# Scores and maxima in two strips of 64 rows, and one key tile of scores and value products in turn

## The chip, the cores and the metric

The kernel is one program on one core of a Trainium2 chip. The metric is device time in microseconds of a whole launch. Five engines run side by side: TensorE (matmuls, and the weight loads ahead of them), VectorE, ScalarE, GpSimd and the sync engine, which here only issues DMAs. They meet at semaphores. TensorE writes its results to banks of PSUM, and VectorE and ScalarE take them from there.

## What is computed

One decoder layer for 16 sequences of 256 tokens of width 128, with a context of 1601 keys of width 64 for each. It has three stages, each followed by a layer norm over the residual sum: a selective scan, cross attention, and a mixture of eight experts of which each token uses one. The change is in the cross attention:

```python
qh = (q @ Wq + bq).reshape(B, LQ, HEADS, D_K).transpose(0, 2, 1, 3)   # 16 heads of 8
kh = (k @ Wk + bk).reshape(B, LKV, HEADS, D_K).transpose(0, 2, 1, 3)
vh = (v @ Wv + bv).reshape(B, LKV, HEADS, D_K).transpose(0, 2, 1, 3)
scores = einsum('bhqd,bhkd->bhqk', qh, kh) * scale
attn = softmax(scores, axis=-1)
out = einsum('bhqk,bhkd->bhqd', attn, vh)
concat = out.transpose(0, 2, 1, 3).reshape(B, LQ, D_MODEL)
return concat @ Wo + bo
```

## The kernel before

The attention stage takes one sequence ("batch") after another, 16 in all, in a loop that every engine has for itself. In a batch the 16 heads stand in four groups `g` of four heads, and the 1601 keys in 13 tiles of 128 (`KT`), the last with 65. A step is one key tile of one group: `STEPS` = 52 a batch. The loop body is written out in 26 turns `t` of two steps.

Keys and queries are float32 split into a high and a low part, so that products of float32r matmuls are exact enough. `stack` holds for each group, on partitions, three blocks of 32 rows (4 heads x 8 dimensions): high keys with high queries, low keys with high queries, high keys with low queries. `qblk` holds the queries again, once for each head, with the rows of other heads set to zero by the mask `own`. A matmul over the 96 rows (`SR`) therefore gives the scores of one head.

Three kinds of matmuls use these:

- The maxima ("units", `unit`, line 1381): the queries as weights, a quarter of the keys (400 or 402 columns) streamed, to `ps_m`, which has three buffers of one bank. VectorE (`reduce`, line 1565) takes the maximum over each. A group has 32 units (4 heads x 2 query tiles x 4 quarters), a batch 128. They run `AHEAD` = 45 units ahead of the scores; `units_at` spreads them over the steps by a list of costs. A unit waits until the reduce three units back is done.
- The scores (line 1433): a key tile as weights, two heads with 256 queries each streamed (512 columns), over 97 rows, of which the last adds the negative maximum of each query (row `SR` of `qblk`, sent there by `fill_row` from `negT`, against ones in `stack`). They go to `ps_s`, three buffers of one bank. ScalarE takes the exponent to `pT` (line 1521). Each step has two such halves. A half waits until the exponent three halves back is done.
- The value products (`attend`, line 1393): for one step, four heads, the values as weights (32 columns, each head in its own 32 columns of the array), and `pT` streamed, summed in `ps_o` over the 13 key tiles. They run two steps behind the scores.

Everything else of TensorE in the loop (transposes of the context, projections of keys, queries and values, the output projection, router logits) goes through one bank, `ps_x`, in 27 "rounds" a batch: `ROUNDS` says after which step a round comes. Each round waits until the one before it is drained, by ScalarE or by VectorE.

A turn of TensorE is in order: the four score halves, each followed by one unit; the round of the first step, if there is one; the value products of two earlier steps; the units that are left; the round of the second step. ScalarE has the four exponents, then the drain of the first step, the copy of a finished `ps_o`, and the drain of the second. VectorE has the first four reduces, the drain of the first step, the other reduces, the drain of the second, and small steps of the layer norm and the routing.

The sync queue refills `stack` for the next batch (`fill_stack`, four DMAs a group) and sends the row of maxima. GpSimd splits keys (`split_keys`, `split`), fills `qblk` (`spread_q`) and adds the bias to the values (`spread_v`). Ahead of the loop the first batch is prepared, and the first 45 units run with nothing else on TensorE.

## Time and profile before

| | before |
|---|---|
| median of 3 runs | 2290.32 us (2285.32 to 2290.91) |
| the profiled execution | 2285.05 us, span 2280.9 us |
| mean granted TensorE clock | 0.929 |
| TensorE matmuls, weight loads | 1988.5 us (87%), 1375.4 us (60%) |
| VectorE, ScalarE, GpSimd | 1799.8 us (79%), 1347.5 us (59%), 877.0 us (38%) |

The span goes from the first to the last instruction. Busy times of engines overlap; a busy TensorE is not TensorE at its peak, since the end of a matmul is modelled and includes its way through the array. The granted clock is a share of 2.4 GHz: 1.00 is 2.4 and 0.50 is 1.2 GHz. The scan takes about the first 515 us, the attention stage lasts from there to about 2050 us, and the experts take the rest.

### The profile page before, as it was taken

To read this page: it belongs to the slowest core of one execution; us is meant where nothing else is said; L and a number is where in the kernel's file an instruction comes from. 1 tells how busy PE (TensorE), PEld (TensorE's weight loads), DVE (VectorE), ACT (ScalarE), POOL (GpSimd) and SP (SyncE) were. 2 spreads that over 40 slices of the span, in tenths; PEclk is the share of its full clock that TensorE was granted. 3 is DMA by queue.
4 is the path that set the end of the run, shared out by engine and by line. 5 is a ranking of instruction groups with operands and counts; after the bars stand their busy time and mean duration, and the time that the engine had idled before them with its cause. 6 is when DMAs were issued, how large, how long until landed. Compare 5 with 4: busy or idle time off the path is not lost. (4 is left out here: it accounts for less than half of the span.)

```text
span 2280.9 us, 49691 instructions
## 1 busy us (share of the span) xinstructions
PE 1988.5 (87%) x13882; PEld 1375.4 (60%) x13883; DVE 1799.8 (79%) x3954; ACT 1347.5 (59%) x2667; POOL 877.0 (38%) x1324
## 2 busy tenths in 40 slices
PE   3566656665999999999999999999999999995997
PEld 2454545453666666666666666666666666663665
DVE  6999999987787777877877878778777787774554
ACT  3554444441666666666666666666666666662554
POOL 3555555564143244333432433334323343341222
PEclk8878787775999999999999999999999999995999
DMA  6400000003111121110211121202111112122100
GB/s 232 182 1 0 0 0 1 0 0 72 22 40 41 26 53 32 35 38 22 53 32 35 40 45 31 42 22 53 32 35 38 37 38 43 24 53 51 28 26 21
DMA packets 67877, 89.74 MB, mean 39 GB/s; under 512 B 41279, under 2 KB 54092, under 8 KB 67838
## 3 DMA queue, kind: packets, MB, share of 16 engines
q1 hardware_dynamic: 65502, 84.93, 15.6%
q0 software_dynamic: 2336, 4.35, 0.6%
q8 instruction: 17, 0.28, 0.1%
q14 instruction: 22, 0.18, 0.0%
HBM read 19.16 MB, written 21.71 MB: 18 GB/s over the span
## 5 line engine op out<-in xcount | busy, mean ns | idle before, releaser
L1570 DVE TENSOR_REDUCE mx<-ps_m 128x1 f32<-128x400 f32 (+1 forms) x2093 | 1076.2, 566 | 320.0 <-PE ps_m L1390 317.9
L1521 ACT ACTIVATE pT<-ps_s 128x512 f32<-128x512 f32 (+1 forms) x1664 | 862.0, 601 | 339.2 <-PE ps_s L1433 301.0
L1390 PE MATMUL ps_m<-stack,qblk 96*128 96x400 f32 (+1 forms) x2093 | 766.0, 375 | 12.8 <-DVE mx L1570 5.1
L1433 PE MATMUL ps_s<-qblk,stack 97*128 97x512 f32 (+1 forms) x1664 | 687.8, 413 | 12.5 <-ACT pT L1521 12.4
L1390 PEld LDWEIGHTS ps_m<-stack,qblk 96*128 96x128 f32 x2093 | 395.5, 191 | 210.6 <-DVE mx L1570 160.4
L1402 PE MATMUL ps_o<-pT,V 128*32 128x256 f32 (+1 forms) x6672 | 447.1, 385 | 0.0
L1433 PEld LDWEIGHTS ps_s<-qblk,stack 97*128 97x128 f32 (+1 forms) x1664 | 308.7, 186 | 128.5 <-ACT pT L1521 70.6
L1262 POOL TENSOR_TENSOR qblk<-stack,own 96x1024 fp32r<-96x1024 f32 x68 | 128.8, 1894 | 429.4 <-DMA stack<-parts 224.5
L1402 PEld LDWEIGHTS ps_o<-pT,V 128*32 128x32 f32 (+1 forms) x6672 | 174.3, 109 | 153.5 <-ACT pT L1521 52.4
L1255 POOL TENSOR_TENSOR parts<-kq,unit_col 128x1601 fp32r<-128x1601 f32 (+1 forms) x32 | 55.4, 1731 | 392.1 <-ACT kq L1473 390.9
L376 POOL TENSOR_TENSOR dB<-du,b_sb 128x1024 f32<-128x1024 f32 x56 | 172.7, 3084 | 74.0 <-ACT b_sb L574 65.8
L1272 POOL TENSOR_TENSOR V<-vn,bv 128x32 f32<-128x32 f32 (+1 forms) x884 | 188.1, 250 | 10.6 <-POOL qblk L1262 7.4
L447 PE MATMUL ps_y<-hC,ident 128*128 128x256 f32 x512 | 166.0, 486 | 10.6 <-DVE y L776 5.5
L854 DVE TENSOR_TENSOR_SCAN h<-dA,dB 128x1024 f32<-128x1024 f32 x64 | 172.0, 2688 | 0.8 <-ACT dA L581 0.7
L447 PEld LDWEIGHTS ps_y<-hC,ident 128*128 128x128 f32 x512 | 124.0, 251 | 38.4 <-DVE y L776 7.1
L386 POOL TENSOR_TENSOR hC<-h,c_sb 128x1024 f32<-128x1024 f32 x32 | 85.5, 2673 | 145.4 <-DVE h L854 83.0
L440 PE MATMUL ps_c<-bc,pick 128*128 128x256 f32 x256 | 52.3, 333 | 88.7 <-DVE hC L863 78.4
L581 ACT ACTIVATE dA<-delta,a_neg 128x255 f32<-128x255 f32 x256 | 108.5, 498 | 21.8 <-DVE h L854 16.2
L1809 POOL DMA_INDIRECT out_dram<-out_rows,idt x39 | 38.3, 983 | 167.6 <-DVE out_rows L2026 159.7
L440 PEld LDWEIGHTS ps_c<-bc,pick 128*128 128x128 f32 x256 | 41.2, 224 | 98.7 <-DVE hC L863 87.0
L574 ACT ACTIVATE b_sb<-ps_b 128x1024 f32<-128x1024 f32 x64 | 64.9, 1014 | 48.6 <-PE ps_b L440 48.6
L157 POOL DMA_INDIRECT x_slots<-xsc,slot x34 | 34.1, 1002 | 113.6 <-DVE slot L145 102.3
(312 smaller groups left out, 2191.4 us busy)
## 6 DMA issues: line engine op xcount, KB each, us to landing
stack<-parts SPq DMA_DIRECT2D x136, 232.1 KB, 3.4
x_slots<-zero SPq DMA_DIRECT2D x32, 516.0 KB, 15.6
stack<-parts SPq DMA_DIRECT2D x68, 200.1 KB, 2.7
keys<-in_ctx_dram SPq DMA_DIRECT2D x18, 384.0 KB
w<-in_L_ffn_w_dram SPq DMA_DIRECT2D x8, 512.0 KB, 7.3
xt<-x_slots SPq DMA_DIRECT2D x40, 64.5 KB, 1.8
stack<-parts SPq DMA_DIRECT2D x68, 32.0 KB, 2.3
w<-in_L_ffn_w_dram SPq DMA_DIRECT2D x8, 256.0 KB, 4.6
```

The costliest lines, as they stand in the source:

```text
L376: pool.tensor_tensor(out=dB[:, c % 2, :, :], in0=du[:, :].unsqueeze(1).to_broadcast([P, CH, L]), in1=b_sb[:, c % 2, :, :], op=ALU.mult).th ...
L440: last = pe.matmul(ps[:, n, :], pick[:, c * CH + n, :], bc[:, par, s, :], start=True, stop=True)
L447: last = pe.matmul(ps_y[:, 0:L], ident[:, :], hC[:, hc_buf(c), n, :], start=(c == 0 and n == 0), stop=(c == NCH - 1 and n == CH - 1))
L581: last = act.activation(dA[:, c % 2, n, 1:], delta[:, 1:], ACT.Exp, scale=a_neg[:, k:k + 1])
L854: dve.tensor_tensor_scan(flat(h[:, c % 2, :, :]), flat(dA[:, c % 2, :, :]), flat(dB[:, c % 2, :, :]), 0.0, ALU.mult, ALU.add).then_inc(S[" ...
L1262: pool.tensor_tensor(out=qblk[0:SR, g, :, :], in0=stack[0:SR, g, LK:].bitcast(F32).unsqueeze(1).to_broadcast([SR, HG, L]), in1=own[:, :, : ...
L1272: pool.tensor_tensor(out=V[0:p, t, heads, 0:DK], in0=vn[0:p, t, cols].rearrange("p (h d) -> p h d", d=DK), in1=b_v[0:p], op=ALU.add).then_ ...
L1390: pe.matmul(ps_m[:, m_buf(w), 0:cols], qblk[0:SR, g, head, P * tile:P * tile + P], stack[0:SR, g, k0:k0 + cols], start=True, stop=True).th ...
L1402: last = pe.matmul(ps_o[32 * h:32 * h + 32, g % 2, :], V[0:r, kt, HG * g + h, :], pT[0:r, s % (2 * PAIRED), h, :], start=(kt == 0), stop=( ...
L1433: pe.matmul(ps_s[0:r, half % 3, :, :], stack[0:SR + 1, g, P * kt:P * kt + r], qblk[0:SR + 1, g, 2 * i:2 * i + 2, :], start=True, stop=True ...
L1521: act.activation(pT[0:r, step % (2 * PAIRED), 2 * i:2 * i + 2, :], ps_s[0:r, half % 3, :, :], ACT.Exp, scale=DK ** -0.5).then_inc(S["exps" ...
L1570: dve.reduce_max(mx[:, par, u // 4, quarter:quarter + 1], ps_m[:, m_buf(w), 0:QUARTER[quarter][1]], AX.X).then_inc(S["reduced"], 1)
```

## The change

`SR` rows are laid out in two strips. Strip 0 is rows 0 to 63, strip 1 rows 64 to 127, and each holds two heads of the group: three blocks of 16 rows (`SROWS` = 48) and, in the row after them, the maxima. Rows 49 to 63 are not used; a memset fills rows 32 to 63 with ones ahead of the first fill, and `own` gives zero there. A score matmul now runs over the 49 rows of its strip, a unit over the 48 rows of its strip, and the two of a pair, one in each strip, stand next to each other. `unit_of` orders the units so that two in a row are of different strips. The pair has one wait, for the buffer of its second matmul. `fill_stack` has eight DMAs of 16 rows a group instead of four of 32, `fill_row` has two instead of one.

The turn of TensorE has a new order. First step: the two scores, all pairs of units but the last (none, one or two), the first step's round, the value products of one step. Second step: the two scores, the last pair of units, the value products of the other step, the second step's round. Of the 26 turns, 13 have three pairs of units, 12 have two and one has one. `AHEAD` is 46.

```diff
-AHEAD = UNITS + 13
+AHEAD = UNITS + 14
-SR = 3 * 32
+STRIP, SROWS = 64, 48
+SR = STRIP + SROWS
+ROW_IN = 2 * 16
-def units_at(s):
-
-    return [AHEAD + v for v in range(BUNITS * sum(COST[:s]) // sum(COST), BUNITS * sum(COST[:s + 1]) // sum(COST))]
+def units_at(t):
+
+
+    upto = lambda n: BUNITS // 2 * sum(COST[:n]) // sum(COST)
+    return [AHEAD + v for v in range(2 * upto(2 * t), 2 * upto(2 * t + 2))]
+
+
+def unit_of(w):
+
+
+    u = w % UNITS
+    strip, v = u % 2, u // 2
+    return w // UNITS % G4, strip, 2 * strip + v // 8, v // 4 % 2, v % 4
...
-                rows = slice(32 * g, 32 * g + 32)
-                sp.dma_start(stack_w[0:32, g, 0:LK], k_hi[rows, :].bitcast(F32)).then_inc(stack_in[g], 16)
...
+                for strip in range(2):
+                    rows = slice(32 * g + 16 * strip, 32 * g + 16 * strip + 16)
+                    first, second, third = (slice(STRIP * strip + 16 * n, STRIP * strip + 16 * n + 16) for n in range(3))
+                    sp.dma_start(stack_w[first, g, 0:LK], k_hi[rows, :].bitcast(F32)).then_inc(stack_in[g], 16)
+                    sp.dma_start(stack_w[first, g, LK:], q_hi[rows, :].bitcast(F32)).then_inc(stack_in[g], 16)
+                    sp.dma_start(stack_w[second, g, :], parts[rows, 0:LK + L].bitcast(F32)).then_inc(stack_in[g], 16)
+                    sp.dma_start(stack_w[third, g, :], parts[rows, LK + L:].bitcast(F32)).then_inc(stack_in[g], 16)
...
         def _(pool):
-            pool.memset(own[:, :, :], 0.0).then_inc(S["own_done"], 1)
+            pool.memset(stack[32:STRIP, :, :].bitcast(F32), 1.0).then_inc(S["gap_done"], 1)
+            pool.wait_ge(S["gap_done"], 1)
+            pool.memset(own3[:, :, :, :], 0.0).then_inc(S["own_done"], 1)
...
+            def units(w, b):
+
+                if w % UNITS == 0:
                     pe.wait_ge(S["qblk_ready"], b * G4 + w // UNITS + 1)
-
-                pe.wait_ge(S["reduced"], w + 1 if w < AHEAD else released(b, BUNITS, w - AHEAD) + AHEAD)
-                pe.matmul(ps_m[:, m_buf(w), 0:cols], qblk[0:SR, g, head, P * tile:P * tile + P], stack[0:SR, g, k0:k0 + cols],
-                          start=True, stop=True).then_inc(S["units"], 1)
+                pe.wait_ge(S["reduced"], w + 2 if w < AHEAD else released(b, BUNITS, w + 1 - AHEAD) + AHEAD)
+                for v in (w, w + 1):
+                    g, strip, head, tile, quarter = unit_of(v)
+                    rows = slice(STRIP * strip, STRIP * strip + SROWS)
+                    k0, cols = QUARTER[quarter]
+                    pe.matmul(ps_m[:, m_buf(v), 0:cols], qblk[rows, g, head, P * tile:P * tile + P], stack[rows, g, k0:k0 + cols],
+                              start=True, stop=True).then_inc(S["units"], 1)
...
+                    todo = units_at(t)
+                    for step in (2 * t, 2 * t + 1):
                         g, kt = step // KT, step % KT
                         r = P if kt < KT - 1 else KR
...
+                        if kt == 0:
+                            pe.wait_ge(S["row_in"], b * (ROW_IN * G4) + ROW_IN * (g + 1))
+                        pe.wait_ge(S["exps"], released(b, HALVES, 2 * step + 1))
+                        for strip in range(2):
+                            rows = slice(STRIP * strip, STRIP * strip + SROWS + 1)
+                            pe.matmul(ps_s[0:r, (2 * step + strip) % 3, :, :], stack[rows, g, P * kt:P * kt + r],
+                                      qblk[rows, g, 2 * strip:2 * strip + 2, :], start=True, stop=True).then_inc(S["scores"], 1)
+                        for w in todo[:-2:2] if step == 2 * t else todo[-2::2]:
+                            units(w, b)
+                        if step == 2 * t:
+                            pair_rounds(2 * t, b)
+                        due = attended(t)
+                        for old in due[:1] if step == 2 * t else due[1:]:
+                            if old < 0:
+                                attend(b - 1, G4 - 1, KT + old)
+                            else:
+                                attend(b, old // KT, old % KT)
                     pair_rounds(2 * t + 1, b)
...
-                quarter = u % 4
-                dve.wait_ge(S["units"], b * BUNITS + w + 1)
+                g, strip, head, tile, quarter = unit_of(w)
+                if strip == 0:
+                    dve.wait_ge(S["units"], b * BUNITS + w + 2)
...
                     todo = units_at(t)
-                    for w in todo[:4]:
+                    for w in todo[:-2]:
                         reduce(w, b)
                     pair_drain(2 * t, b)
-                    for w in todo[4:]:
+                    for w in todo[-2:]:
                         reduce(w, b)
                     pair_drain(2 * t + 1, b)
```

## Rows read from the trace of the kernel before

**Rows 1.** Stage windows: window, length; busy PE, PEld, DVE, ACT, POOL; clock, DMA, GB/s

```profile
556.00:560.00 4.00, 4.00 (x10) 2.42 (x9) 4.00 (x9) 0.00 (x0) 3.84 (x11) 0.50 0.30 63
600.00:1900.00 1300.00, 1281.64 (x10261) 866.23 (x10262) 1017.96 (x2512) 881.75 (x1780) 470.81 (x966) 1.00 0.17 37
```

**Rows 2.** The score matmuls: ns min/median/max, first and last start

```profile
L1433 PE MATMUL ps_s<-qblk,stack x1664: 389/397/797, 573.6 to 2046.6; 97*128 97x512 f32 x171, 97*65 97x512 f32 x14
```

**Rows 3.** The page's costliest groups: busy us, mean ns, idle before it and releaser

```profile
L1390 PE MATMUL ps_m<-stack,qblk 96*128 96x400 f32 (+1 forms) x2093 | 766.0, 375 | 12.8 <-DVE mx L1570 5.1
L1433 PE MATMUL ps_s<-qblk,stack 97*128 97x512 f32 (+1 forms) x1664 | 687.8, 413 | 12.5 <-ACT pT L1521 12.4
```

**Rows 4.** Timeline, a pair with five units: start us, us, engine, line, tile, count

```profile
1025.30 1.07 PE L1402 MATMUL ps_o<-pT,V 128*32 128x256 f32 x16
...
1028.10 0.35 PE L1390 MATMUL ps_m<-stack,qblk 96*128 96x400 f32 x1
1028.38 0.85 PE L1402 MATMUL ps_o<-pT,V 128*32 128x256 f32 x12
```

**Rows 5.** Timeline, the start of a pair with four units

```profile
1002.86 1.07 PE L1402 MATMUL ps_o<-pT,V 128*32 128x256 f32 x16
1003.86 0.19 PEld L1433 LDWEIGHTS ps_s<-qblk,stack 97*128 97x128 f32 x1 [0.41 <-ACT pT L1521]
...
1003.97 0.19 PEld L1390 LDWEIGHTS ps_m<-stack,qblk 96*128 96x128 f32 x1
1004.20 0.35 PE L1390 MATMUL ps_m<-stack,qblk 96*128 96x400 f32 x1
...
1004.38 0.39 PE L1433 MATMUL ps_s<-qblk,stack 97*128 97x512 f32 x1
...
1004.39 2.06 ACT L1521 ACTIVATE pT<-ps_s 128x512 f32<-128x512 f32 x4 [0.79 <-PE ps_s L1433]
1004.58 1.06 DVE L1570 TENSOR_REDUCE mx<-ps_m 128x1 f32<-128x400 f32 x2 [0.77 <-PE ps_m L1390]
1004.61 0.35 PE L1390 MATMUL ps_m<-stack,qblk 96*128 96x402 f32 x1
```

**Rows 6.** Timeline, the value products of a single key tile

```profile
972.48 0.64 PE L1402 MATMUL ps_o<-pT,V 65*32 65x256 f32 x8
973.04 0.19 PEld L1390 LDWEIGHTS ps_m<-stack,qblk 96*128 96x128 f32 x1 [0.41 <-DVE mx L1570]
```

**Rows 7.** Timeline, a unit that waits for a reduce

```profile
962.72 2.01 DVE L1570 TENSOR_REDUCE mx<-ps_m 128x1 f32<-128x400 f32 x4
...
963.34 0.45 PE L1390 MATMUL ps_m<-stack,qblk 96*128 96x402 f32 x1 [0.28 <-DVE mx L1570]
```

**Rows 8.** Timeline, a score that waits for an exponent

```profile
967.62 2.03 ACT L1521 ACTIVATE pT<-ps_s 65x512 f32<-65x512 f32 x4
968.26 0.19 PEld L1433 LDWEIGHTS ps_s<-qblk,stack 97*128 97x128 f32 x1 [1.16 <-ACT pT L1521]
```

**Rows 9.** Timeline, the experts' stage, a two-row matmul between full ones

```profile
2101.36 0.39 PE L1857 MATMUL e_ps_h<-w,x_hi 128*128 x1
2101.68 0.50 PE L1854 MATMUL e_ps_h<-b,two 2*128 x1
2102.10 0.51 PE L1857 MATMUL e_ps_h<-w_hi,x_hi 128*128 x1
```

**Rows 10.** Timeline, the first units ahead of the loop

```profile
550.10 16.14 PE L1390 MATMUL ps_m<-stack,qblk 96*128 96x400 f32 x33 [4.51 <-issue]
550.88 15.50 DVE L1570 TENSOR_REDUCE mx<-ps_m 128x1 f32<-128x400 f32 x32 [7.64 <-PE ps_m L1390]
```

**Rows 11.** Timeline, one DMA of the stack's refill on the sync queue

```profile
992.01 0.58 SPq L1167 DMA_DIRECT2D stack<-parts  x1
```

**Rows 12.** Timeline, GpSimd ahead of the loop

```profile
519.27 0.20 POOL L1219 MEMSET tri<- 128x128 f32 x1
...
527.04 1.83 POOL L1241 TENSOR_TENSOR keys<-keys,unit_col 128x768 fp32r<-128x768 f32 x2 [7.21 <-DMA keys<-in_ctx_dram]
```

More of the change, by code:

```diff
@@ L1083, in attention_stage @@
         own = sb("own", [SR, HG, 1])
+        own3 = sb("own3", [SR, 2, 2, 3])
         unit_col = sb("unit_col", [P, 1])
@@ L1108, in attention_stage @@
         ps_x = pb("ps_x", [P, 512])
-        names = ("w_in w_split keys2_ready first_split zero_done small_done set_done own_done scores exps pv "
+        names = ("w_in w_split keys2_ready first_split zero_done small_done set_done own_done gap_done scores exps pv "
                  "units reduced neg_ready bank_full bank_free row_in "
@@ L1179, in _ @@
             sp.wait_ge(S["parts_ready"], 4)
+            sp.wait_ge(S["gap_done"], 1)
             for g in range(G4):
@@ L1408, in _ @@
             pe.wait_ge(S["set_done"], 1)
-            for w in range(AHEAD):
-                unit(w, 0)
+            for w in range(0, AHEAD, 2):
+                units(w, 0)
                 if w == UNITS:
@@ L1424, in _ @@
                 for t in range(STEPS // 2):
-                    todo = units_at(2 * t) + units_at(2 * t + 1)
-                    for half in range(4 * t, 4 * t + 4):
-                        step, i = half // 2, half % 2
+                    todo = units_at(t)
+                    for step in (2 * t, 2 * t + 1):
                         g, kt = step // KT, step % KT
                         r = P if kt < KT - 1 else KR
-                        if kt == 0 and i == 0:
-                            pe.wait_ge(S["row_in"], b * (16 * G4) + 16 * (g + 1))
-                        pe.wait_ge(S["exps"], released(b, HALVES, half))
-                        pe.matmul(ps_s[0:r, half % 3, :, :], stack[0:SR + 1, g, P * kt:P * kt + r],
-                                  qblk[0:SR + 1, g, 2 * i:2 * i + 2, :], start=True, stop=True).then_inc(S["scores"], 1)
-                        if todo:
-                            unit(todo.pop(0), b)
@@ L1437, in _ @@
-                    pair_rounds(2 * t, b)
-                    for step in attended(t):
-                        if step < 0:
-                            attend(b - 1, G4 - 1, KT + step)
-                        else:
-                            attend(b, step // KT, step % KT)
-                    for w in todo:
-                        unit(w, b)
+                        if kt == 0:
+                            pe.wait_ge(S["row_in"], b * (ROW_IN * G4) + ROW_IN * (g + 1))
+                        pe.wait_ge(S["exps"], released(b, HALVES, 2 * step + 1))
@@ new lines, in _ @@
+                        for strip in range(2):
+                            rows = slice(STRIP * strip, STRIP * strip + SROWS + 1)
[5 more added lines that the diff above has]
+                            pair_rounds(2 * t, b)
@@ L1547, in _ @@
             for g in range(G4):
-                dve.memset(stack[SR:SR + 1, g, 0:LK].bitcast(F32), 1.0)
+                dve.memset(stack[96:SR + 1, g, 0:LK].bitcast(F32), 1.0)
             dve.sem_inc(S["reduced"], CREDIT3)
```

50 lines of the change are left out of this document (24 added, 26 removed).

## The prediction

> **What bounds the kernel now.** I read the stage windows first, then the span of the scores, then the timeline of single pairs of key tiles, then the places where TensorE stood waiting. The attention loop is the longest stage. In its middle 1300 us TensorE is busy 98.6%, VectorE 78%, ScalarE 68% and GpSimd 36%, and the granted clock is 1.00 all through [rows 1]. The scores run from 573.6 to 2046.6 us, so a batch takes 1473 / 16 = 92.1 us [rows 2]. The matmuls of scores and maxima hardly ever find TensorE idle: 12.5 + 12.8 us in all, 1.6 us a batch [rows 3]. So TensorE's own order and its costs set the time; a batch that spends less there is faster only down to VectorE's 72 us (78% of 92.1), and only if no wait on a returned buffer takes the place of the matmul.
>
> A pair of key tiles with four score matmuls, five maxima ("units") and both value products, and no bank round, takes 1028.38 - 1025.30 = 3.08 us [rows 4]. With 128 units for 26 pairs (4.92 each) I take 3.06 us, so 26 pairs are 79.6 us; the other 12.5 us of a batch are the 27 bank rounds and the waits, 10.9 us without the 1.6 us of rows 3.
>
> The prices inside a pair: a score takes 0.23 us to the next start and a unit 0.18 us (1004.38 to 1004.61, 1004.20 to 1004.38) [rows 5]; a weight load ahead of which nothing streams is bare for 0.11 us (1003.86 to 1003.97) [rows 5]; the value products start 0.28 us after the last unit's start, of which 0.18 is the unit and 0.10 empty [rows 4]; two tiles of value products take 1.00 us until the next weight load starts and one tile takes 0.56 us [rows 5, 6], so each block costs 0.44 us a tile and 0.12 us once. One change from square matmuls to value products and back thus costs 0.10 + 0.12 + 0.11 = 0.33 us. The returns: a unit's result is read 0.03 us after its end, which is 0.35 us after its start (1004.20, 0.35, 1004.58) [rows 5]; a reduce lasts 0.57 us, and the next is started 0.48 us behind; the waiting unit's weights start 0.05 us after the first reduce ends (962.72 + 0.57 = 963.29, 963.34) [rows 7]. Scores: ScalarE starts 0.53 us after the weight load (1003.86, 1004.39) [rows 5], an exp lasts 0.60 us and the score starts 0.05 us after it (967.62 + 0.60, 968.26) [rows 8]: a chain of 1.18 us.
>
> **The change part by part.** *Strips.* Two scores of one key tile (heads 0, 1 on rows 0 to 48 and heads 2, 3 on rows 64 to 112) can stream at once, and so can two units. If they do, 52 x 0.23 = 12.0 us and 64 x 0.18 = 11.5 us leave a batch. No two row strips run in the trace of before. The nearest rows are the value products: 8 more instructions of 256 columns add 0.44 us [rows 5, 6], 4650 columns a us, where a unit moves its 400 in 0.18 us, 2200 a us. That is possible only with column strips side by side, so I take it that two row strips stream so too. Their weight loads stay as many. I take them one after another (0.11 each, as before), the other end being side by side.
>
> *One key tile a turn.* The value products now leave and re-enter 52 times a batch instead of 26: 26 x 0.33 = 8.6 us back.
>
> *A step with one pair of units.* From its first weight load: loads at 0 and 0.11, scores at 0.11 and 0.22, units at 0.34 and 0.45, value products 0.27 later at 0.72, and 0.56 for them: 1.28 us. The exp chain wants at least 1.18 us between steps, so it is just hidden; the first unit waits for the reduce of the pair before, which takes 0.11 + 0.38 + 0.57 + 0.05 = 1.11 us, also just hidden.
>
> *A step with two pairs of units.* There are three buffers for the maxima, so a pair may start only when the first reduce of the pair before it is done, and now two pairs follow each other directly. The first pair's second unit starts at 0.45, ends at 0.80, VectorE reads from 0.83 to 1.40, the next weights start at 1.45, its units at 1.56 and 1.67, the value products at 1.94, end of step 2.50 us. The second pair costs 1.22 us where two single units cost 0.36. Queued behind that wait on TensorE are the bank round, the value products and the next scores, and ScalarE behind those. Before, the same three buffers were taken by single units with scores between them, and that wait was nearly nil [rows 3]. By the kernel's cost list 13 of the 26 turns get three pairs, 12 get two, one gets one: 13 x (2.50 + 1.28) + 12 x 2.56 + (1.18 + 1.28) = 82.3 us for the steps, against 79.6 us before.
>
> *Bank rounds.* Their work of 10.9 us stays. Before, they were in the same array mode as scores and units; now the scores and units use 64-row strips, so each of the rounds stands beside one more change of mode. The price of a change of row mode stands in the experts' stage: a two-row matmul follows a full one that streams until 2101.36 + 0.21, its weights start at 2101.68, the next full weights at 2102.10 [rows 9]: each change leaves some 0.10 us empty and 0.11 us of bare weight load, 0.21 us. Seven of the 27 stand where TensorE waits anyway (below): 20 x 0.21 = 4.2 us (bounds 0 and 5.7).
> The Trainium skill, page "TensorEngine Tiling (Array Packing)", section Key Properties, says that a change of the tiling mode drains TensorE; this case's 0.10 us on either side of the value products agrees, and by that rule the changes cost what is summed above.
>
> *Waits on the one bank.* In seven turns both places have a round (out, q, max 1, ctx 2, k 1, v 1, v 3 come second). ScalarE drains the first only after the exps of both steps: exp start 0.53, second exp 0.48 behind, so busy to 1.61, drain to about 2.2 us after the second step's start, while TensorE asks at 1.28 us. That is up to 0.9 us each, 6.3 us; before, the second round came after four scores, two value products and a unit and found it drained. I take 4 us (0 to 6.3), for some of it stands in place of the next step's exp wait.
>
> Batch: 82.3 + 10.9 + 4.2 + 4.0 = 101.4 us against 92.1: +9.3, x 16 = +149 us.
>
> *Before the loop.* 45 units ran at the pace of VectorE, 16.14 / 33 = 0.49 us each, at the lower clock of 1.2 GHz (0.50) [rows 10]. Now 23 pairs each wait for a first reduce: 0.78 us from load to reduce (550.10 to 550.88), 0.57, 0.05 and up to 0.2 for the second load: 1.4 to 1.6 us, 23 x 1.45 = 33 us against 22: +11 us. Four more fill DMAs ahead of the first group at 0.58 us each: +2.3 us [rows 11]. The new memset of 7428 columns on GpSimd stands ahead of the key split; 128 columns took 0.20 us, so at most 11.6 us, and GpSimd waited 7.2 us there for the keys [rows 12]: 0 to 4.4 us, taken as 0. In the loop the doubled fills and the two row DMAs fall on the sync queue, 16 more fills x 0.58 = 9.3 us and 4 more row DMAs a batch of a queue that is mostly free; the cover is the distance between a group's last use and its next units, and if it were gone it would cost 2.3 us for each group at most.
>
> Sum: 149 + 11 + 2.3 = +162 us. The profiled execution took 2285.05 us (span 2280.9), so 2447 us. The median of the runs shown is 2290.3, 5 us more, which I take along in part: **2450 us**.
>
> **The rivals.** *Faster, since the weight loads of two strips also run side by side and the bank waits vanish.* Then a one-pair step has scores at 0.11, units at 0.34, value products at 0.61, end 1.17, held to 1.18 by the exp chain; a two-pair step has its units at 0.34, the reduce from 0.72 to 1.29, weights 1.34, units 1.45, end 1.45 + 0.27 + 0.56 = 2.28. 13 x 3.46 + 12 x 2.36 + 2.36 = 75.7, + 10.9, + 27 x 0.10 = 2.7: 89.3 us a batch, -2.8 x 16 = -45, +13 before the loop: 2285 - 32 = 2253 us. It decides for faster once a batch is under 91.3 us, so nearly every unknown must fall well. For it: the strips share no rows. Against it: the double pair's wait rests on measured returns and stays. Chance 0.16.
> The page "TensorEngine Tiling (Array Packing)", section Key Properties, says that different tiles can do their weight loads and matmuls in parallel; by that rule this rival is the one to expect in this term, and no row of before shows such a load.
>
> *The strips don't overlap,* as if the change did not do what it says. One-pair step: last unit at 0.11 + 0.46 + 0.18 = 0.75, end 1.58; two-pair step: reduce from 1.13 to 1.70, weights at 1.75, last unit 2.04, end 2.87. 13 x 4.45 + 12 x 3.16 + 3.1 = 98.9, + 10.9 + 4.2 + 3 = 117.0: +24.9 x 16 = 398, +15: 2698 us. Against it speak the column strips. Chance 0.10.
>
> *The clock stays at 1.2 GHz.* Before, it was 0.50 all through the units ahead of the loop and rose only in the first dense turns [rows 1, 10]. With waits in those turns it may rise late. At half the clock a step's scores, units and value products (0.23 + 0.18 + 0.44) take about 0.75 us more with their loads, 39 us a batch, so half the batches low would give 2450 + 8 x 39 = 2762 us. Chance 0.05.
>
> **How the numbers follow.** Main case 0.65 (its own range 2320 to 2540: switches and bank waits at their lower bounds take 16 x 8.2 = 131 us off, at their upper ones they add 61, and waits not listed may add some 30 more), faster rival 0.16, no overlap 0.10, clock 0.05, the rest, 0.04, near no change. The range from 2255 to 2640 leaves out half of the faster rival, the two slowest, some 0.2. About 0.3% (7 us) is what a measurement of this kernel can tell from no change. Faster 0.17, same 0.03, slower 0.80.
>
> **What would show it.** Strips: two scores starting within 0.12 us of each other. Double pair: a maxima weight load that waits on VectorE about 1.1 us after the one before, 208 times. Changes of mode: a gap of 0.10 us and a bare load on both sides of every value product and round. Bank waits: round k 1 or v 1 waiting on ScalarE. Batch period 101 us; TensorE's idle before the maxima grown from 12.8 to some 200 us. I am wrong if the period is under 92, if the loads of a pair start together, or if value products of one tile cost other than 0.56 us.

## The result, and the profile after

| | before | after |
|---|---|---|
| median, us | 2287.84 (2285.32 to 2290.91) | 3020.44 (2975.22 to 3037.92) |
| ratio, 95% interval | 1 | 1.3071 (1.2951 to 1.319) |
| profiled execution / its span, us | 2285.05 / 2280.9 | 3005.86 / 3002.0 |
| scores, first and last start, us | 573.6, 2046.6 | 585.8, 2760.7 |
| one batch, us | 92.1 | 135.9 |

The change makes the kernel 31% slower. I had forecast 2450 us and a range of 2255 to 2640 us: the sign was right, the size was not. The executions of after scatter (2975.22 to 3037.92 us), and the ratio and every difference from it below take the two fast ones of the four, whose mean is 2990.54 us.

The stage windows of the kernel after, with the columns of [rows 1]: window, length; busy PE, PEld, DVE, ACT, POOL with counts; granted clock, DMA share, GB/s.

```profile
600.00:2700.00 2100.00, 1877.57 (x11149) 752.78 (x11141) 1159.05 (x2736) 994.35 (x1935) 508.29 (x1038) 0.61 0.17 25
```

[Rows 1] had a busy TensorE (98.6%) at a clock of 1.00. Now it is 89% busy, and the clock is 0.61 on average. The page's line of the granted clock over the whole span shows that this is no slow start but goes on through the loop, until the stages behind it:

```profile
PEclk8777777577656556557676556556656555657699
```

The score matmuls of after, ns min/median/max and first and last start, as in [rows 2]. The batch is (2760.7 - 585.8) / 16 = 135.9 us. The median matmul takes 790 ns, near the maximum of 794, where [rows 2] had 397 of 797: most of them now run at the lower level of the clock.

```profile
L1459 PE MATMUL ps_s<-qblk,stack x1664: 438/790/794, 585.8 to 2760.7; 49*128 49x512 f32 x171, 49*65 49x512 f32 x14
```

The page's costliest groups, with the columns of [rows 3]:

```profile
L1415 PE MATMUL ps_m<-stack,qblk 48*128 48x400 f32 (+1 forms) x2094 | 529.8, 504 | 170.1 <-DVE mx L1597 162.3
L1459 PE MATMUL ps_s<-qblk,stack 49*128 49x512 f32 (+1 forms) x1664 | 584.8, 700 | 8.1 <-ACT pT L1547 7.7
```

TensorE's idle time ahead of the maxima has grown from 12.8 us in [rows 3] to 170.1 us, 162.3 of it ended by VectorE's reduce: the predicted wait of the second pair (some 200 us). The weight loads of the maxima waited for a reduce 231 times, some 22 of them ahead of the loop; 208 were forecast in the loop. The waits of after: us in total, times, longest us.

```profile
PEld ps_m L1415 <- DVE mx L1597: 275.5, 231, 1.3
```

TensorE's idle time ahead of the scores stayed small (8.1 after 12.5).

**What a step looks like at full clock.** The timeline of after: start us, us, engine, line, tile, count. The first five rows answer to [rows 4, 5]; then comes a step with two pairs of units and a short bank round, which answers to [rows 7].

```profile
1500.85 0.19 PEld L1459 LDWEIGHTS ps_s<-qblk,stack 49*128 49x128 f32 x2 [0.41 <-ACT pT L1547]
1500.86 0.50 PE L1459 MATMUL ps_s<-qblk,stack 49*128 49x512 f32 x2
1501.19 0.34 PE L1415 MATMUL ps_m<-stack,qblk 48*128 48x400 f32 x2
1501.46 0.64 PE L1427 MATMUL ps_o<-pT,V 65*32 65x256 f32 x8
1502.04 0.50 PE L1459 MATMUL ps_s<-qblk,stack 49*128 49x512 f32 x2
...
1522.13 0.50 PE L1459 MATMUL ps_s<-qblk,stack 49*128 49x512 f32 x2
1522.46 0.34 PE L1415 MATMUL ps_m<-stack,qblk 48*128 48x400 f32 x2
1523.50 0.45 PE L1415 MATMUL ps_m<-stack,qblk 48*128 48x400 f32 x2 [0.70 <-DVE mx L1597]
1523.88 0.44 PE L1397 MATMUL ps_x<-ident,oS 128*128 128x128 f32 x2
1524.25 0.64 PE L1427 MATMUL ps_o<-pT,V 128*32 128x256 f32 x8
1524.82 0.50 PE L1459 MATMUL ps_s<-qblk,stack 49*128 49x512 f32 x2
```

The strips do what the change says: two scores take 0.50 us together, and one right behind value products took as long in the kernel before (0.39 elsewhere, [rows 5]), as its timeline shows:

```profile
1003.86 0.50 PE L1433 MATMUL ps_s<-qblk,stack 97*128 97x512 f32 x1
```

Their two weight loads take 0.19 us together, as one did [rows 5]. A step with one pair takes 1502.04 - 1500.86 = 1.18 us. The step with two takes 2.69 us, of which the second pair's start comes 1.04 us after the first's, and 0.37 us (1523.88 to 1524.25) is the bank round.
The Trainium skill, page "TensorEngine Tiling (Array Packing)", section Key Properties, says that different tiles can load weights and multiply in parallel; the two loads in 0.19 us agree.

**Where the clock falls.** The stage windows of after, 4 us each:

```profile
1524.00:1528.00 4.00, 4.00 (x40) 1.73 (x40) 3.51 (x8) 2.17 (x4) 1.13 (x1) 1.00 0.43 52
1528.00:1532.00 4.00, 2.60 (x22) 1.16 (x18) 2.53 (x5) 2.45 (x5) 3.52 (x14) 1.00 0.00 0
1532.00:1536.00 4.00, 2.77 (x18) 1.07 (x22) 1.06 (x2) 0.30 (x1) 3.10 (x4) 0.55 0.00 0
1536.00:1540.00 4.00, 3.89 (x17) 1.80 (x18) 2.68 (x8) 2.44 (x6) 1.39 (x2) 0.50 0.00 0
...
1568.00:1572.00 4.00, 4.00 (x30) 1.37 (x29) 2.60 (x9) 1.08 (x2) 0.00 (x0) 0.50 0.00 0
1572.00:1576.00 4.00, 3.30 (x20) 1.62 (x22) 1.99 (x4) 1.66 (x3) 0.00 (x0) 0.83 0.00 0
1576.00:1580.00 4.00, 3.28 (x30) 1.98 (x34) 3.40 (x8) 2.27 (x5) 2.26 (x1) 1.00 0.00 0
```

TensorE's waits ahead of the fall, from the timeline of after:

```profile
1529.52 0.71 PE L1403 MATMUL ps_x<-wo,ccT 128*128 128x128 f32 x4 [0.70 <-ACT ccT L1510]
1531.55 0.45 PE L1415 MATMUL ps_m<-stack,qblk 48*128 48x400 f32 x2 [0.70 <-DVE mx L1597]
1533.23 0.69 PE L1362 MATMUL ps_x<-ident,xs 128*128 128x128 f32 x2 [1.24 <-POOL xs L1253]
```

Between 1528 and 1536 us TensorE waits three times, for 0.70, 0.70 and 1.24 us, and the clock goes from 1.00 (2.4 GHz) to 0.50 (1.2 GHz). The 0.55 of its window puts the fall at about 1532.4 us (an estimate), inside the third wait. It returns only near 1573 us, after some forty microseconds at half speed, with more waits in them. A step at the lower level, again from the timeline of after:

```profile
1248.03 0.79 PE L1459 MATMUL ps_s<-qblk,stack 49*128 49x512 f32 x2
1248.63 0.53 PE L1415 MATMUL ps_m<-stack,qblk 48*128 48x400 f32 x2
1249.09 1.08 PE L1427 MATMUL ps_o<-pT,V 128*32 128x256 f32 x8
1250.10 0.79 PE L1459 MATMUL ps_s<-qblk,stack 49*128 49x512 f32 x2
```

It takes 2.07 us where it takes 1.18 at full clock. The kernel after also has whole stretches of thirteen key tiles at full clock, three in all. Here is one of them, and then the same stretch of the program in the next batch:

```profile
1496.85:1518.15 21.30, 18.42 (x177) 8.47 (x173) 19.30 (x54) 14.71 (x28) 6.65 (x16) 1.00 0.27 40
1620.49:1652.67 32.18, 29.70 (x177) 11.52 (x173) 19.56 (x54) 14.38 (x27) 6.65 (x16) 0.55 0.18 26
```

The same 177 matmuls take 21.30 us at a clock of 1.00 and 32.18 us at 0.55, with nothing in the program changed.
The Trainium skill, page "TensorE: Matmul & The Clock Gate", section "HAM oscillation — how this bites in real kernels", describes a kernel that is throttled again and again and starts each stretch cold, since its matmuls are separated by DMA waits of 3 to 5 us. The toggling in these windows agrees; the waits ahead of this fall are shorter, 1.24 us at most.

### The profile page after: what moved, and what is told of

The parts are those of the page before. It is cut to its first block and busy times, and to the rows that moved or that the text cites. A ratio compares the mean times of both kernels' runs of the same rounds, so it can differ in the third digit from the quotient of the medians.

```text
span 3002.0 us, 47933 instructions
## 1 busy us (share of the span) xinstructions
PE 2485.6 (83%) x13883; PEld 1175.9 (39%) x13884; DVE 1855.5 (62%) x3955; ACT 1385.8 (46%) x2667; POOL 881.6 (29%) x1323
## 5 line engine op out<-in xcount | busy, mean ns | idle before, releaser
L1597 DVE TENSOR_REDUCE mx<-ps_m 128x1 f32<-128x400 f32 (+1 forms) x2094 | 1106.7, 570 | 929.8 <-PE ps_m L1415 913.1
L1547 ACT ACTIVATE pT<-ps_s 128x512 f32<-128x512 f32 (+1 forms) x1664 | 902.4, 594 | 1041.6 <-PE ps_s L1459 1033.7
L1427 PE MATMUL ps_o<-pT,V 128*32 128x256 f32 (+1 forms) x6672 | 794.0, 568 | 0.5 <-ACT oS L1521 0.5
L1415 PE MATMUL ps_m<-stack,qblk 48*128 48x400 f32 (+1 forms) x2094 | 529.8, 504 | 170.1 <-DVE mx L1597 162.3
L1459 PE MATMUL ps_s<-qblk,stack 49*128 49x512 f32 (+1 forms) x1664 | 584.8, 700 | 8.1 <-ACT pT L1547 7.7
L1459 PEld LDWEIGHTS ps_s<-qblk,stack 49*128 49x128 f32 (+1 forms) x1664 | 209.6, 249 | 522.7 <-ACT pT L1547 303.4
L1415 PEld LDWEIGHTS ps_m<-stack,qblk 48*128 48x128 f32 x2094 | 295.5, 280 | 287.3 <-DVE mx L1597 275.5
L1287 POOL TENSOR_TENSOR qblk<-stack,own 112x1024 fp32r<-112x1024 f32 x68 | 128.8, 1894 | 769.0 <-DMA stack<-parts 579.8
L1427 PEld LDWEIGHTS ps_o<-pT,V 128*32 128x32 f32 (+1 forms) x6672 | 163.5, 132 | 325.0 <-issue 273.4
L1388 PE MATMUL ps_x<-w_kv,ctxT 128*128 128x128 f32 (+1 forms) x432 | 74.5, 321 | 23.5 <-ACT vn L1504 23.5
```

Of the source, the lines that this page charges most:

```text
L1287: pool.tensor_tensor(out=qblk[0:SR, g, :, :], in0=stack[0:SR, g, LK:].bitcast(F32).unsqueeze(1).to_broadcast([SR, HG, L]), in1=own[:, :, : ...
L1415: pe.matmul(ps_m[:, m_buf(v), 0:cols], qblk[rows, g, head, P * tile:P * tile + P], stack[rows, g, k0:k0 + cols], start=True, stop=True).th ...
L1427: last = pe.matmul(ps_o[32 * h:32 * h + 32, g % 2, :], V[0:r, kt, HG * g + h, :], pT[0:r, s % (2 * PAIRED), h, :], start=(kt == 0), stop=( ...
L1459: pe.matmul(ps_s[0:r, (2 * step + strip) % 3, :, :], stack[rows, g, P * kt:P * kt + r], qblk[rows, g, 2 * strip:2 * strip + 2, :], start=T ...
L1547: act.activation(pT[0:r, step % (2 * PAIRED), 2 * i:2 * i + 2, :], ps_s[0:r, half % 3, :, :], ACT.Exp, scale=DK ** -0.5).then_inc(S["exps" ...
L1597: dve.reduce_max(mx[:, par, 2 * head + tile, quarter:quarter + 1], ps_m[:, m_buf(w), 0:QUARTER[quarter][1]], AX.X).then_inc(S["reduced"], 1)
```

## The experiments

My theory after the result: the structure costs what was forecast, and the rest is the clock, which falls because strips and waits leave TensorE's array streaming less of the time. The rivals: the order of the steps alone is the cause; or the strips alone are; or the engines' return chain sets the pace and the clock is only its companion.

Three kinds of number stand with each run: the median and ratio, the granted clock from 700 to 1950 us, and the full-clock batch, which is the sum of the shortest of each of the four stretches of thirteen key tiles at a clock of 1.00. For before that sum is 25.3 + 21.8 + 20.3 + 24.5 = 91.9 us. The windows' rows, from 700 to 1950 us, have the columns of [rows 1]. For the kernel before, and after:

```profile
700.00:1950.00 1250.00, 1232.92 (x9897) 834.00 (x9896) 979.94 (x2416) 847.49 (x1709) 459.48 (x945) 1.00 0.18 37
```

```profile
700.00:1950.00 1250.00, 1119.01 (x6697) 448.21 (x6694) 693.57 (x1639) 596.98 (x1160) 310.69 (x641) 0.61 0.17 25
```

**The order alone, and the strips alone.** The first kernel keeps the changed turns, and the old rows:

```diff
-                    rows = slice(STRIP * strip, STRIP * strip + SROWS)
-                    pe.matmul(ps_m..., qblk[rows, g, head, ...], stack[rows, g, ...], ...)
+                    pe.matmul(ps_m..., qblk[0:SR, g, head, ...], stack[0:SR, g, ...], ...)
```

> The new order of the turn alone (one key tile of scores and of value products a step, units in pairs with one wait), the matmuls over 96 and 97 rows as before. Three theories on the changed kernel's low granted clock (0.52 to 0.76 in its loop). Order: the waits and the 52 blocks of value products a batch make the clock fall; then the clock in the loop is under 0.8 here too and the time above 2900 us. Strips: matmuls over half the rows, two at a time, leave the array with less streaming; then the clock stays at 1.00 here and the time is that of serial steps, 117 us a batch, 2285 + 16 x 25 = about 2680 us. Streaming share as a whole (strips and waits together): here scores and units stream twice as long as in the changed kernel, so the clock is 0.9 or more, about 2700 us.

The second keeps the strips and goes back to a turn of two key tiles, with one unit pair after each score pair and both value products behind them (the units still go in pairs with one wait, unlike before):

```diff
+                        if todo:
+                            units(todo[0], b)
+                            todo = todo[2:]
+                    pair_rounds(2 * t, b)
+                    for old in attended(t):
...
+                    for w in todo[::2]:
+                        units(w, b)
                     pair_rounds(2 * t + 1, b)
```

> The strips alone, in the turn of before: scores and a pair of units, scores and a pair of units, round, value products of two tiles, the pair that is left, round. Order theory: clock 1.00; a turn is 1.18 us for the first step (exp chain), 0.62 for the second, 1.00 for the value products and 0.2 for a third pair: 2.9 us, 26 x 2.9 + 14 us for rounds = 89 us a batch, about 2250 us. Strips theory and streaming-share theory: the clock is low in the loop, 0.5 to 0.8, and the time near that of the changed kernel, 2800 to 3100 us.

The order alone: 2663.58 us, 1.1642 (1.1608 to 1.1676). The strips alone: 2753.01 us, 1.2033 (1.1869 to 1.2196). Their windows, the order alone and then the strips alone:

```profile
700.00:1950.00 1250.00, 1113.21 (x7949) 627.04 (x7945) 821.92 (x1943) 703.90 (x1379) 365.57 (x746) 0.98 0.14 30
```

```profile
700.00:1950.00 1250.00, 1095.16 (x7439) 510.78 (x7440) 764.49 (x1822) 670.78 (x1290) 344.32 (x709) 0.72 0.19 28
```

With the new order alone TensorE is busy 1113 us, as in the kernel after (1119), and yet the clock is 0.98, not 0.61. So the share of busy time, read off the page, does not tell a low clock; the strips do the difference, in which two matmuls on half the rows share their time. Nor do the waits for the reduce tell it. The order alone has nearly those of after (153.3 us where after has 162.3):

```profile
L1391 PE MATMUL ps_m<-stack,qblk 96*128 96x400 f32 (+1 forms) x2094 | 596.2, 366 | 157.3 <-DVE mx L1572 153.3 <-issue 4.0
```

The order alone loses at full clock: 33.4 + 24.4 + 25.7 + 29.2 = 112.7 us a batch. The strips take 12 us of that back (100.8, below) and pay for it in clock. The theory in which the order was all the cause of the low clock fell with both kernels: it wanted over 2900 us of the first and 2250 us of the second. Strips alone lower the clock to 0.72, strips and new order to 0.61, the new order alone to 0.98.

**Every score matmul twice**, with the waits as they are:

```diff
-                        for strip in range(2):
-                            pe.matmul(ps_s..., ...).then_inc(S["scores"], 1)
+                        for again in range(2):
+                            for strip in range(2):
+                                last = pe.matmul(ps_s..., ...)
+                                if again:
+                                    last.then_inc(S["scores"], 1)
```

> The changed kernel with each pair of scores issued twice into the same buffers, the semaphore with the second: more streaming by 0.23 us a step at full clock, nothing else. If the low clock comes from too little streaming, the clock is higher than the changed kernel's 0.66 over the span and the time may fall in spite of the added work: with the clock at 1.00 all through, 90 + 52 x 0.23 = 102 us a batch, 2460 us; half restored, some 2800 us. If half-row matmuls as such keep it low, the clock stays and the time grows by 52 x 0.43 x 16 = 360 us to about 3370 us.

3047.24 us, 1.3319 (1.3228 to 1.3409): 832 useless pairs of scores cost 57 us in all, 0.07 us a pair, where 0.23 us were expected at the full clock and 0.43 us at the low one. The clock rose from 0.61 to 0.73 and paid for most of them, though not for the fall to some 2800 us that I had expected of a clock half restored:

```profile
700.00:1950.00 1250.00, 1098.93 (x7429) 497.90 (x7427) 675.18 (x1591) 581.86 (x1127) 299.77 (x620) 0.73 0.17 25
```

**Useless matmuls in the wait.** If the clock falls because TensorE idles, work put into the idle time must make the kernel faster. Ahead of each second pair of units three matmuls of constants over 64 rows go into a score buffer that is overwritten later (two edits: the wait for the buffer, and the matmuls):

```diff
-                        for w in ...:
+                        for n, w in enumerate(...):
+                            if n == 1:
+                                pe.wait_ge(S["exps"], released(b, HALVES, 2 * step + 2))
+                                for again in range(3):
+                                    pe.matmul(ps_s[:, (2 * step + 2) % 3, ...], w_kv[0:STRIP, 0, 0, :], w_kv[0:STRIP, ...], ...)
                             units(w, b)
```

> The changed kernel with three extra matmuls of 512 columns over 64 rows (constants, into the score buffer that is free) ahead of the second pair of units, where TensorE waits 0.8 us for a reduce in 13 of 26 turns: added streaming only where it stood idle. If the waits of the second pair make the clock fall: clock near 1.00 and 2250 to 2350 us. If the share of streaming in all steps decides: partly restored, 2500 to 2900 us. If half-row matmuls keep it low: unchanged, 3000 to 3100 us.

2665.07 us, 1.1648 (1.1614 to 1.1682): more work made it 325 us faster. The clock is 0.81, not yet 1.00. A variant with one such matmul more in every turn came out at 2738.94 us, the mean of 2779.04 and 2698.84 us, and decides nothing:

> The changed kernel with three extra matmuls ahead of the second pair of units, and one more ahead of the last pair in each turn, where TensorE does not wait: 26 x 0.21 x 16 = 87 us of pure work at full clock. Streaming-share theory: the loop's clock rises over the 0.82 of the three alone, and the time falls under its 2665 us in spite of the work, to 2400 to 2550 us. If the clock does not hang on the share: 2750 us.

Two matmuls over all 128 rows in the place of the three over 64 rows stream fewer columns:

```diff
-                                for again in range(3):
+                                for again in range(2):
-                                    pe.matmul(..., w_kv[0:STRIP, 0, 0, :], w_kv[0:STRIP, :, :, :]..., ...)
+                                    pe.matmul(..., w_kv[:, 0, 0, :], w_kv[:, :, :, :]..., ...)
```

> As the kernel with the fill, but two extra matmuls over all 128 rows instead of three over 64, in the same wait: two thirds of the streaming, twice the rows, and two changes of mode. If the clock goes by how long the array streams: lower than with three (0.82), near 0.75, and 2700 to 2800 us. If it goes by how many rows work: higher, 0.9, and 2550 us or less.

2637.39 us, 1.1528 (1.1456 to 1.1601), clock 0.85. Fewer columns on more rows hold the clock no worse, against both expectations (under 2550 or over 2700 us). The two kernels differ in more than that, so the cause stays open.

**The old turn with strips, and the same fill.** The kernel of strips alone with two, and with four, 64-row matmuls after the first step of each turn:

```diff
                         if step == 2 * t:
+                            pe.wait_ge(S["exps"], released(b, HALVES, 2 * step + 2))
+                            for again in range(FILL):
+                                pe.matmul(ps_s..., w_kv[0:STRIP, 0, 0, :], w_kv[0:STRIP, ...], ...)
```

> The strips in the turn of before, with two extra matmuls of 512 columns over 64 rows (constants, into the free score buffer) between the first and the second step, where TensorE waits some 0.6 us for an exponent in every turn. It costs nothing at full clock. Streaming-share theory: the clock in the loop rises from 0.72 (strips in the old turn without them) to 0.9 or more, and the time goes to 89 to 95 us a batch, 2250 to 2350 us. If half-row matmuls as such hold the clock down: unchanged, 2700 to 2800 us.

> The same with four extra matmuls instead of two: 0.9 us, so 0.3 to 0.4 us more than the wait takes, 26 x 0.35 x 16 = 145 us of pure work at full clock. Streaming-share theory: clock 1.00 all through the loop, about 2400 us; under the one with two only if that one still spends much of the loop at 1.2 GHz. Half-row theory: clock as low as before, about 2900 us.

Two: 2519.87 us, 1.0978 (1.0925 to 1.1031), clock 0.92. Four: 2625.95 us, 1.1428 (1.1356 to 1.15), clock 0.91. Two give back 233 us of the strips' loss; the next two cost 106 us. Both lie between what the theories gave them (2250 to 2350 or 2700 to 2800 us; 2400 or 2900 us), and so miss it. The windows of the kernel with four show its two kinds of stretch, the one that holds the rounds out, x and q, and the next:

```profile
1030.53:1068.69 38.16, 34.16 (x221) 19.75 (x220) 19.29 (x47) 16.98 (x33) 9.13 (x19) 0.73 0.19 30
1068.69:1096.80 28.11, 26.25 (x213) 16.04 (x213) 19.54 (x46) 17.89 (x37) 7.21 (x4) 1.00 0.02 4
```

Three of its stretches run at full clock, in 28.1 + 23.9 + 22.4 us, 2.8 us a batch more than with two fills; the first one does not and takes 38.2 us, where two fills have 26.8 at full clock. So the 106 us are in part the work and in part the clock again. At full clock a batch with two fills takes 27.5 + 22.6 + 21.5 + 26.8 = 98.4 us. So even with the old turn and the full clock the strips don't win. A pair of units is issued only when two of the three buffers are free, and it waits for a reduce that a single unit did not need: TensorE's idle time ahead of the maxima that a reduce ends is 85.3 us, with 5.1 in [rows 3], which is at most 5.0 of the 6.5 us a batch. The cause of the rest stays open.

**The drain of the first bank round earlier.** ScalarE drains it after the exps of its own step, not behind both steps:

```diff
-                    pair_drain(2 * t, b)
+                        if half == 4 * t + 1:
+                            pair_drain(2 * t, b)
```

It was run with the fill of the second pair's wait, alone, and on the kernel with the order alone:

> The changed kernel with the three extra matmuls in the second pair's wait, and ScalarE drains the first step's round right after that step's exponents instead of after both steps'. In the kernel with the fill alone the four stretches of 13 steps take at best 31.4, 20.0, 21.3 and 28.7 us; the first and the last hold most rounds. If the waits on the one bank are what makes them long: some 0.9 us for each of six or seven turns is gone, so they take 28 and 26 us, and with fewer waits the clock rises over 0.82: 2450 to 2550 us. If the bank waits cost little: 2640 to 2690 us as with the fill alone (2665).

> The changed kernel with ScalarE's early drain alone, no extra matmul. The early drain took 207 us off the kernel with the fill (2665 to 2458). At full clock the four stretches shrink by 3 to 4 us in sum, 60 us over the 16 batches; the rest would be the clock's. If the clock gains as much without the fill: 2750 to 2850 us; if it stays at 0.61 in the loop: 2900 to 2960 us.

> The new order with full rows (2664 us, clock 0.97) and ScalarE's early drain. If the bank waits of the new order cost the predicted 4 us a batch at full clock, it takes 64 us off: 2600 us; with the clock's last 3% some 20 more. If the early drain pays only through the clock: 2640 to 2660 us.

With the fill: 2458.19 us, 1.0745 (1.0708 to 1.0782), clock 0.89. Alone: 2561.76 us, 1.12 (1.1004 to 1.1396), clock 0.83, 429 us under the kernel after, more than either theory had allowed. On the order alone, where the clock hardly moves (0.98 to 1.00), it is worth 96 us: a batch goes from 112.7 to 31.4 + 23.8 + 25.7 + 27.3 = 108.2 us at full clock, 4.5 us, 72 us in all. So the bank waits themselves are 4.5 us a batch, and in the strips' kernel the larger part of the 429 us is clock. The windows, the drain alone and then with the order alone:

```profile
700.00:1950.00 1250.00, 1118.10 (x8549) 482.54 (x8549) 884.44 (x2087) 764.72 (x1484) 396.54 (x813) 0.83 0.22 32
```

```profile
700.00:1950.00 1250.00, 1146.97 (x8380) 652.52 (x8379) 863.56 (x2054) 749.63 (x1457) 386.16 (x783) 1.00 0.15 31
```

**All waits filled, the order and drains of the change untouched.** This run separates clock from structure: the fill of the second pair's wait, and three 128-row matmuls ahead of the rounds at which TensorE waits:

```diff
                     kind, n = ROUNDS[s]
+                    if kind in ("out", "x", "q", "turn") or (kind, n) in (("ctx", 2), ("k", 1), ("v", 1), ("v", 3)):
+                        pe.wait_ge(S["exps"], released(b, HALVES, 2 * s + 2))
+                        for again in range(3):
+                            pe.matmul(ps_s..., w_kv[:, 0, 0, :], w_kv[:, :, :, :]..., ...)
                     bank_round(kind, n, round_of(b, kind, n), b)
```

> The changed kernel's own order with no change to ScalarE's drains, and extra matmuls ahead of the second pair of units and of the rounds out, x, q, turn, context 2, k 1, v 1 and v 3, that is in all the longer waits. It asks how much of the 733 us is the order and its waits at full clock and how much the clock. If the prediction's sum (101 us a batch) was right for the full clock: clock 1.00 in the loop, 101 to 103 us a batch, 2430 to 2470 us. If the full clock alone would have made the change faster (89 us a batch): under 2290 us.

2469.21 us, 1.0796 (1.0767 to 1.0825): nothing was taken from the kernel after, constants' matmuls were added (each time behind a wait for the score buffer that they use), and it is 521 us faster. Its windows, and its timeline where one stretch of thirteen key tiles ends, a batch apart each time:

```profile
700.00:1950.00 1250.00, 1202.54 (x9664) 591.62 (x9661) 924.26 (x2179) 783.21 (x1543) 412.15 (x847) 0.98 0.23 34
...
1302.00:1404.00 102.00, 98.09 (x804) 48.09 (x804) 76.69 (x184) 64.66 (x128) 34.33 (x73) 1.00 0.23 33
```

```profile
1209.60 0.45 PE L1465 MATMUL ps_s<-qblk,stack 49*65 49x512 f32 x2
...
1310.41 0.45 PE L1465 MATMUL ps_s<-qblk,stack 49*65 49x512 f32 x2
...
1411.29 0.45 PE L1465 MATMUL ps_s<-qblk,stack 49*65 49x512 f32 x2
```

At full clock the changed order's batch is 1310.41 - 1209.60 = 100.8 us, and 100.9 the next. The fills add little to it: the stretch that after runs in 21.3 us at full clock takes 21.3 here too, and the one with the largest difference takes 20.7 us where the fill of the second pair's wait alone gave 20.0.

**The best that was found.** The early drain with the fills of the second pair's wait and of the rounds (three 128-row matmuls ahead of out, x, q and turn, two ahead of ctx 2); and the same with the second and third pair of units behind the value products, so that a reduce has their time to finish, and two matmuls in place of three, ahead of the next turn's first pair:

```diff
-                        for w in todo[:-2:2] if step == 2 * t else todo[-2::2]:
+                        for w in at[f"a{step % 2}"]:
                             units(w, b)
...
                                 attend(b, old // KT, old % KT)
+                        for w in at[f"b{step % 2}"]:
+                            units(w, b)
```

> The kernel with the fill and ScalarE's early drain, and extra matmuls (128 rows, 512 columns, two or three) also ahead of the rounds that wait for ScalarE or GpSimd (out, x, q, turn, context 2). In the kernel before this the clock is 1.00 in the middle two stretches and 0.83 or less in the stretch that holds out, x and q. If idle time is what lets the clock fall, that stretch goes to 0.95 and more, from some 31 to 27 us, and the time from 2458 to 2380 us. If not, 2460 to 2500 us.

> As the one with more fills, but in the turns with three pairs of units the second and the third stand behind the value products of the two steps, so that only the next turn's first pair waits for a reduce, 0.66 instead of 1.13 us: 13 x 0.47 = 6 us a batch at full clock, and two extra matmuls in that wait instead of three. If the clock holds at 0.95 or more: 2290 to 2350 us, the best these changes can come to and near the kernel before. If it falls for want of the third fill: 2450 us.

2378.45 us, 1.0398 (1.0338 to 1.0458), clock 1.00; and 2377.97 us, 1.0396 (1.0362 to 1.043), clock 0.96. The first one's fill at work, in its timeline: three matmuls lie in the second pair's wait, whose units start 1.05 us after the first pair's, as they did without (1.04).

```profile
1507.17 0.35 PE L1416 MATMUL ps_m<-stack,qblk 48*128 48x400 f32 x2
1507.36 0.92 PE L1471 MATMUL ps_s<-w_kv 64*128 64x512 f32 x3
1508.22 0.45 PE L1416 MATMUL ps_m<-stack,qblk 48*128 48x400 f32 x2
```

Its batch at full clock is 27.3 + 19.7 + 21.3 + 27.4 = 95.8 us, that of the second 26.5 + 20.0 + 20.7 + 26.9 = 94.1 us, both above the 91.9 of before. I had hoped for 2290 to 2350 us from the second. No version with strips beat the kernel before.

## Why the prediction was wrong

The difference in spans is 3002.0 - 2280.9 = 721 us, and it splits so:

| part | predicted | measured |
|---|---|---|
| before the loop | +13.3 | 585.8 - 573.6 = +12.2 |
| order and strips at full clock | +149 | (100.8 - 92.1) x 16 = +139 |
| clock | 0 | (135.9 - 100.8) x 16 = +562 |
| behind the last score | 0 | (3002.0 - 2760.7) - (2280.9 - 2046.6) = +7 |

**The step that failed is the clock.** The sum took every duration of the loop at the full clock. The low clock stood only among the rivals, at 0.05, and as one that "may rise late"; in fact it rose and fell through all sixteen batches. I had read in [rows 1] that TensorE was busy 98.6% of the time and the clock was 1.00, and had not asked what a change does to the clock that halves the time in which scores and units stream and puts an idle wait of 0.7 us or more into every turn with two pairs in a step. The price of a low step came out right by luck: 1.28 + 0.75 = 2.03 us was forecast and 2.07 us measured, but as 1.18 + 0.89, a step too long and a surcharge too small. The share of the time at the low clock was wrong, and that alone moves the result out of the range: 2450 + 562 is 3012 us, where the profiled execution took 3006. That the clock, and not the return chain, is the cause of this term is shown by the kernel whose waits are all filled: same order, same drains, 521 us less; and by the kernel after itself, where the same stretch takes 21.30 us at 1.00 and 32.18 us at 0.55. What in the strips lets the clock fall is less well known: the order alone, with nearly the same waits for the reduce, kept 0.98, and the strips alone had 0.72.

**What of the structure was right.** The strips overlap, as the column strips had let me take it. The second pair's wait is the reduce's return: 1.04 us from the first pair's start to the second's (1.11 forecast), 162.3 us of VectorE-ended idle time. One tile's value products take 1502.04 - 1501.46 = 0.58 us to the next scores (0.56, with a load). The early drain takes 4.5 us of bank waits off a batch (4.0 forecast). Eight turns have rounds at both places and not seven; in the one left out (norm 0, then k 2) VectorE drains the first, so the sum does not change. A pair ahead of the loop takes 1.40 us (1.45), from the timeline of after:

```profile
565.88 0.70 PE L1415 MATMUL ps_m<-stack,qblk 48*128 48x400 f32 x2 [0.69 <-DVE mx L1597]
567.28 0.70 PE L1415 MATMUL ps_m<-stack,qblk 48*128 48x400 f32 x2 [0.70 <-DVE mx L1597]
```

The "no overlap" rival tells that the model of the steps holds: without its 4.2 us for strips' changes of mode it gave 98.9 + 10.9 + 3 = 112.8 us a batch, and the kernel with the order alone takes 112.7 us. So close an agreement is partly luck, as the bank waits in it measured 4.5 and not 3 us.

**What came out right by two errors.** I took the weight loads of a pair one after another; they run side by side, which was the faster rival's term. A step with one pair is thus 1.18 us, not 1.28, and one with two some 2.69 - 0.37 = 2.32 us, not 2.50. That makes 13 x (2.32 + 1.18) + 12 x 2.36 + 2.36 = 76.2 us of steps a batch, not 82.3. The 100.8 us of a batch then leave 24.6 us for rounds, changes of mode and bank waits, of which I had 10.9 + 4.2 + 4.0 = 19.1: with the bank waits at 4.5 us, the rounds and the changes of mode cost 20.1 and not 15.1 us. How those 5 us divide between them wasn't tried. The faster rival fell although its term held: it gave 2.7 us to changes of mode and nothing to bank waits, and it too took the full clock.

**GpSimd's memset** was taken at no cost, with a bound of 4.4 us. It took 6.28 us, and the keys' split starts at 526.88 us, where [rows 12] had 527.04. It was hidden, as the timeline of after shows on GpSimd:

```profile
517.03 6.28 POOL L1226 MEMSET stack<- 32x7428 f32 x1 [9.54 <-POOLq L187]
...
526.88 1.83 POOL L1266 TENSOR_TENSOR keys<-keys,unit_col 128x768 fp32r<-128x768 f32 x2 [1.29 <-DMA keys<-in_ctx_dram]
```

What would have shown me wrong was named: the loads of a pair that start together do, and the batch period was 101 us only at full clock.

## What to carry to other kernels

The granted clock belongs to what a change can alter, not to the chip alone: where an edit packs matmuls side by side and leaves waits between them, price the same steps at both levels of the clock, and give the low one a real chance. To find out afterwards, look in the kernel's own trace for the same stretch at both levels, or add matmuls of constants in TensorE's waits: if the kernel gets faster, the clock was a part of the loss. A pair that is issued as one unit needs as many free buffers as it has parts: with three buffers, two pairs in a row here waited for the return of the reader (1.04 us from one start to the next).

## What the runs showed of the hardware that was not expected

- The clock fell after waits of 0.70 and 0.70 us and inside one of 1.24 us, none longer. It then stayed at 1.2 GHz for some forty microseconds, with TensorE busy in windows of 4 us between 2.58 us (1560 to 1564) and 4.00 us (1568 to 1572).
- Equal busy time goes with very different clocks: 1113 of 1250 us at 0.98 with 96-row matmuls one by one, 1119 of 1250 us at 0.61 with pairs on strips. Busy time at 1.2 GHz is also stretched, so in part it is a result of the clock and not its cause.
- Doubling every score matmul cost 57 us in 2991, and filling waits with useless matmuls took 325 to 521 us off.
- What stays open: what it is in the strips that lets the clock fall. Two 128-row matmuls in the wait held 0.85 and three 64-row ones 0.81, one comparison of kernels that differ in more than that (2637.39 and 2665.07 us).
